# Six routing sections of 12, 12, 12, 12, 12 and 4 tiles in place of 12, 12, 12, 12, 8 and 8

**Profile.** One profiled execution on the slowest core, in us unless ns is written; L12 is line 12 of the kernel. 1 busy time (PEld: TensorE's weight loads), 2 busy tenths in 40 slices (PEclk: granted clock), 3 DMA queues, 4 the chain that ended last, 5 costly groups with the idle time before them and its releaser, 6 DMA issues.

```text
span 903.7 us, 23843 instructions
## 1 busy us (share of the span) xinstructions
PE 748.1 (83%) x8562; PEld 522.9 (58%) x8562; DVE 561.1 (62%) x2014; ACT 473.6 (52%) x1347; POOL 265.0 (29%) x284
## 2 busy tenths in 40 slices
PE   6978579867889986898978898999898988999553
PEld 3533267533778643787647786545785457855332
DVE  5866341318675677756656686777874757557544
ACT  5635254622666643656644566555765537663432
POOL 1045146054441057331045004551014430024000
PEclk9989789969899999999989799999999989999755
DMA  8732879663586673566849444381444444432000
GB/s 299 263 100 77 254 194 258 158 172 92 120 194 179 159 148 121 143 158 158 167 129 210 108 125 141 103 179 55 95 142 147 96 99 107 124 109 85 25 12 24
DMA packets 167106, 124.83 MB, mean 138 GB/s; under 512 B 119346, under 2 KB 147796, under 8 KB 166996
## 3 DMA queue, kind: packets, MB, share of 16 engines
q1 hardware_dynamic: 151076, 79.20, 36.3%
q0 software_dynamic: 14368, 41.96, 14.9%
q10 hardware_dynamic: 1552, 2.15, 0.7%
HBM read 39.90 MB, written 55.84 MB: 106 GB/s over the span
## 4 chain that ended last, share of the span: by engine, by line
PE 57%; DVE 15%; ACT 11%; issue 8%; DMA 5%; SPq 2%; another core or an unknown queue 1%; POOL 1%; DVEq 0%; ACTq 0%; POOLq 0%
PE bank L1688 54%; DMA xe<-x_slots_even 2%; ACT th L1206 2%; ACT hs_high L1214 2%; DVE taken L1507 2%; DVE pre L1510 2%; DVE hid_low L1456 2%; PE bank L1887 2%; SPq L902 2%; DVE left L1368 1%; PE bank L1822 1%; DVE o_ch L1530 1%; DVE full L1449 1%; DVE zs_low L1494 1%
## 5 line engine op out<-in xcount | busy, mean ns | idle before, releaser
L1688 PE MATMUL bank<-xe,w1e_high 128*128 128x128 f16 x1360 | 221.4, 224 | 20.7 <-DMA xe<-x_slots_even 12.8
L1688 PE MATMUL bank<-xs,w_high 128*128 128x512 f16 x512 | 171.9, 389 | 10.4 <-ACT full L1175 4.4
L1688 PE MATMUL bank<-xe,w1e_low 128*128 128x128 f16 x680 | 149.0, 223 | 0.3 <-issue 0.3
L1456 DVE TENSOR_TENSOR hid_low<-full,hid_high 128x512 f16<-128x512 f32 (+1 forms) x152 | 103.1, 678 | 68.0 <-ACT hid_high L1159 37.5
L1688 PEld LDWEIGHTS bank<-xe,w1e_high 128*128 x1360 | 119.7, 99 | 38.2 <-issue 27.4
L1206 ACT ACTIVATE th<-bank 128x64 f32<-128x64 f32 x256 | 57.1, 223 | 154.3 <-PE bank L1688 144.2
L1507 DVE SCALAR_TENSOR_TENSOR taken<-th,zq 128x64 f32<-128x64 f32 x256 | 58.3, 228 | 112.4 <-ACT th L1206 107.3
L1688 PE MATMUL bank<-hs_high,gwt_high 128*128 128x32 f16 x1024 | 80.4, 180 | 56.7 <-ACT hs_high L1214 55.5
L1688 PEld LDWEIGHTS bank<-hs_high,gwt_high 128*128 128x128 f16 x1024 | 66.9, 99 | 92.2 <-ACT hs_high L1214 80.8
L1214 ACT ACTIVATE hs_high<-pre 128x64 f16<-128x64 f32 x256 | 65.4, 255 | 86.1 <-DVE pre L1510 68.9
L1688 PE MATMUL bank<-xs,w_low 128*128 128x512 f16 x256 | 99.8, 390 | 0.0
(11 more groups left out here) (156 smaller groups left out, 1746.8 us busy)
## 6 DMA issues: line engine op xcount, KB each, us to landing
y_slots_even<-y_pair SPq DMA_DIRECT2D x41, 256.0 KB
y_slots_odd<-y_pair SPq DMA_DIRECT2D x41, 256.0 KB
x_res<-in_x_dram SPq DMA_DIRECT2D x16, 512.0 KB
out_dram<-o_tok SPq DMA_DIRECT2D x32, 256.0 KB
x_tok<-in_x_dram SPq DMA_DIRECT2D x14, 512.0 KB
x_slots_even<-zeros POOLq DMA_DIRECT2D x1, 4096.0 KB, 18.5
x_slots_odd<-zeros POOLq DMA_DIRECT2D x1, 4096.0 KB, 14.7
y_got<-in_L_cond_W1e_dram SPq DMA_DIRECT2D x4, 512.0 KB, 11.0
```

Source lines behind the costliest of these rows:

```text
L1456: dve.tensor_tensor(hid[1][:, u.i % NR, some], full32[:, u.i % 2, some], hid[0][:, u.i % NR, some], ALU.subtract).then_inc(s_lo, 1)
L1688: return pe.matmul(out_ap, w, mov, start=start, stop=stop, skip_group_check=True)
```

**Old kernel.**

- median of 3 runs: 913.74 us (901.2 to 915.03)
- the profiled execution: 905.69 us, span 903.7 us
- PE busy: 748.1 us, 83%
- DVE busy: 561.1 us, 62%
- ACT busy: 473.6 us, 52%
- POOL busy: 265.0 us, 29%
- chain that ended last: PE 57%, DVE 15%, ACT 11%, issue 8%, DMA 5%

**Computes.**

```python
# x: 32 sequences x 256 tokens x 256 channels
shared = silu(xf @ w1) * (xf @ w3) @ w2                     # hidden 512
s = sigmoid(concat([xf, tf]) @ router_W)                    # 8 experts
topk_idx = top_k(s + router_bias, 2); gates = s_sel / sum(s_sel)
routed = sum over the two chosen of gate * (gelu(xf @ W1e[e]) @ W2e[e])
x = x + (shared + routed) / 3
# then a recurrence over the 256 time steps, 32 sequences at once
gate = sigmoid(h @ Wh.T + x_t @ Wz.T + b)
h = tanh(h * (1 - alpha) + gate * x_t)
out = x + h of every step
```

**Modification.** The fifth section becomes 12 tiles and the sixth 4. Pairs stay 88 in all (16 five times and 8). The last groups are summed at units 132, 135, 138 and 151 in place of 128, 131, 148 and 151; the last one's four tiles are all summed in one unit. The clearing of the second slot buffer, issued by GpSimd after the first section's scatter, is issued at unit 9. The first section's ranks come one unit earlier. The first steps come at unit 42 in place of 40; steps 192 on begin at unit 136 in place of 132, and steps 224 on at unit 149 in place of 152. The tables are rewritten throughout; their ends are shown.

```diff
-SECTIONS = (12, 12, 12, 12, 8, 8)
+SECTIONS = (12, 12, 12, 12, 12, 4)
...
-         (EXPERT, 4, 0, 12), (SHARED, 4, 0, 8), (EXPERT, 5, 0, 12), (SHARED, 5, 0, 8))
+         (EXPERT, 4, 0, 16), (SHARED, 4, 0, 12), (EXPERT, 5, 0, 8), (SHARED, 5, 0, 4))
...
-for _q, _u in enumerate((36, 39, 42, 60, 62, 65, 83, 86, 89, 104, 107, 111, 128, 131, 148, 151)):
+for _q, _u in enumerate((37, 40, 43, 61, 64, 67, 83, 86, 89, 104, 107, 111, 132, 135, 138, 151)):
     FINISH[_q] = _u
-SUM_AT = {_q: [FINISH[_q] + 2, FINISH[_q] + 3] for _q in range(N_GROUPS) if AHEAD[_q]}
+AT_ONCE = (15,)
+SUM_AT = {_q: [FINISH[_q] + 2 - (_q in AT_ONCE), FINISH[_q] + 3 - (_q in AT_ONCE)] for _q in range(N_GROUPS) if AHEAD[_q]}
...
-RANKS_AFTER = [3, 3, 3, 4, 4, 4]
+RANKS_AFTER = [2, 3, 3, 4, 4, 4]
 NEXT_LEAD = 5
+ZERO_AT = 9
 SCATTER_AT = [[_f + _j * _a // _b for _j in range(_n)] for _n, _f, _a, _b in zip(
-    SECTIONS, (7, 17, 39, 63, 96, 117), (1, 1, 1, 1, 2, 1), (2, 1, 1, 1, 3, 1))]
+    SECTIONS, (7, 18, 39, 63, 96, 118), (1, 1, 1, 1, 2, 1), (2, 1, 1, 1, 3, 1))]
 GATHER_AT = [[_f + _j * _a // _b for _j in range(_n)] for _n, _f, _a, _b in zip(
-    SECTIONS, (32, 56, 80, 100, 124, 144), (1, 1, 1, 1, 1, 1), (2, 2, 2, 2, 2, 2))]
+    SECTIONS, (34, 58, 80, 100, 128, 148), (1, 1, 1, 1, 1, 1), (2, 2, 2, 2, 2, 2))]
...
 PE_AT = {
...
-    (152, 2): ((FILL, 56), (FILL, 57), (FILL, 58), (FILL, 59), (HIGH, 224), (STEP, 224),), (153, 1): ((HIGH, 225),),
...
+    (149, 7): ((FILL, 58), (FILL, 59), (HIGH, 224), (STEP, 224),), (150, 7): ((HIGH, 225),), (150, 9): ((STEP, 225),),
+    (150, 16): ((HIGH, 226),), (150, 17): ((STEP, 226),), (151, 6): ((HIGH, 227), (STEP, 227),),
+    (151, 12): ((HIGH, 228),), (151, 13): ((STEP, 228),), (151, 19): ((HIGH, 229),), (152, 0): ((STEP, 229),),
+    (152, 6): ((HIGH, 230),), (152, 7): ((STEP, 230), (HIGH, 231),), (152, 8): ((STEP, 231), (HIGH, 232),),
...
+            def half(first, i):
+
+                if i % 2 == 0:
+                    pool.wait_ge(s_down, first + i // 2 - DOWN_LAG)
+                else:
+                    pool.wait_ge(s_up, first + i // 2 + 1)
+
...
                     if n == 0:
                         third(SCATTER_AT[0][0], j * TOPK + k)
+                    elif n == 1:
+                        half(SCATTER_AT[1][0], j * TOPK + k)
...
-                    if n == 0:
-                        third(GATHER_AT[0][0], j * TOPK + k)
+                    if n < 2:
+                        third(GATHER_AT[n][0], j * TOPK + k)
...
-                                if not paced and n > 0 and n not in steps:
+                                if not paced and n > 1 and n not in steps:
...
-                if u.i == max(SCATTER_AT[0]):
+                if u.i == ZERO_AT:
                     clear_slots(1, 1, 0, PAIRS[1])
...
-                    if u.i == LOGITS_UNIT[n] + 1:
+                    if u.i == LOGITS_UNIT[n] + (n > 0):
                         act_sigmoid(n)
...
-                    if at == part + 5:
+                    if at == part + 3:
...
-                        if u.i == FINISH[q] + v:
+                        if u.i == FINISH[q] + (0 if q in AT_ONCE else v):
```

More of the change, by code:

```diff
@@ new lines @@
+    (42, 16): ((STEP, 1),), (43, 7): ((HIGH, 2),), (43, 8): ((STEP, 2),), (43, 15): ((HIGH, 3),),
+    (43, 16): ((STEP, 3),), (44, 6): ((HIGH, 4),), (44, 8): ((STEP, 4),), (45, 9): ((HIGH, 5),),
+    (45, 10): ((STEP, 5),), (45, 13): ((HIGH, 6),),
+    (45, 14): ((STEP, 6), (HIGH, 7), (STEP, 7), (FILL, 4), (FILL, 5), (HIGH, 8), (STEP, 8),), (46, 5): ((HIGH, 9),),
+    (46, 6): ((STEP, 9),), (46, 12): ((HIGH, 10),), (46, 13): ((STEP, 10),), (47, 5): ((HIGH, 11),),
+    (47, 6): ((STEP, 11),), (47, 12): ((HIGH, 12), (STEP, 12),), (48, 1): ((HIGH, 13),), (48, 3): ((STEP, 13),),
@@ new lines @@
+    (48, 9): ((HIGH, 14),), (48, 10): ((STEP, 14),), (49, 4): ((HIGH, 15),), (49, 5): ((STEP, 15),),
+    (49, 7): ((FILL, 6), (FILL, 7), (HIGH, 16), (STEP, 16),), (50, 6): ((HIGH, 17), (STEP, 17),),
+    (50, 12): ((HIGH, 18),), (50, 13): ((STEP, 18),), (51, 6): ((HIGH, 19),), (51, 7): ((STEP, 19),),
+    (52, 1): ((HIGH, 20),), (52, 2): ((STEP, 20),), (52, 8): ((HIGH, 21),), (52, 9): ((STEP, 21),),
+    (53, 3): ((HIGH, 22),), (53, 4): ((STEP, 22),), (53, 10): ((HIGH, 23),), (53, 11): ((STEP, 23),),
@@ new lines @@
+    (83, 7): ((HIGH, 86),), (83, 9): ((STEP, 86),), (83, 15): ((HIGH, 87),), (83, 16): ((STEP, 87),),
+    (84, 2): ((HIGH, 88),), (84, 3): ((STEP, 88),), (84, 17): ((HIGH, 89),), (85, 0): ((STEP, 89),),
+    (85, 18): ((HIGH, 90),), (85, 19): ((STEP, 90), (HIGH, 91), (STEP, 91),), (85, 20): ((HIGH, 92), (STEP, 92),),
+    (86, 3): ((HIGH, 93),), (86, 4): ((STEP, 93),), (86, 12): ((HIGH, 94),), (86, 13): ((STEP, 94),),
+    (87, 5): ((HIGH, 95),), (87, 6): ((STEP, 95),),
+    (88, 9): ((FILL, 24), (FILL, 25), (FILL, 26), (FILL, 27), (HIGH, 96), (STEP, 96),), (88, 15): ((HIGH, 97),),
@@ new lines @@
+    (88, 16): ((STEP, 97),), (89, 6): ((HIGH, 98),), (89, 8): ((STEP, 98),), (89, 15): ((HIGH, 99),),
+    (89, 16): ((STEP, 99),), (90, 6): ((HIGH, 100),), (90, 7): ((STEP, 100),), (90, 13): ((HIGH, 101), (STEP, 101),),
+    (91, 6): ((HIGH, 102),), (91, 7): ((STEP, 102),),
+    (91, 12): ((HIGH, 103), (STEP, 103), (FILL, 28), (FILL, 29), (HIGH, 104), (STEP, 104),),
+    (93, 13): ((HIGH, 105), (STEP, 105),), (94, 6): ((HIGH, 106), (STEP, 106),), (94, 12): ((HIGH, 107),),
+    (94, 13): ((STEP, 107),), (95, 6): ((HIGH, 108),), (95, 7): ((STEP, 108),), (95, 12): ((HIGH, 109), (STEP, 109),),
@@ new lines @@
+    (108, 7): ((HIGH, 139), (FILL, 36), (FILL, 37), (STEP, 139),), (108, 14): ((HIGH, 140),),
+    (108, 15): ((STEP, 140),), (109, 5): ((HIGH, 141),), (109, 6): ((STEP, 141),),
+    (109, 14): ((HIGH, 142), (STEP, 142),),
+    (109, 15): ((HIGH, 143), (STEP, 143), (FILL, 38), (FILL, 39), (HIGH, 144), (STEP, 144),),
+    (110, 1): ((HIGH, 145),), (110, 2): ((STEP, 145),), (110, 7): ((HIGH, 146),), (110, 8): ((STEP, 146),),
+    (110, 16): ((HIGH, 147),), (110, 17): ((STEP, 147),), (111, 4): ((HIGH, 148),), (111, 6): ((STEP, 148),),
@@ new lines @@
+    (111, 13): ((HIGH, 149),), (111, 14): ((STEP, 149),), (112, 0): ((HIGH, 150),), (112, 1): ((STEP, 150),),
+    (112, 8): ((HIGH, 151),), (112, 9): ((STEP, 151),),
+    (112, 13): ((FILL, 40), (FILL, 41), (HIGH, 152), (STEP, 152),), (113, 4): ((HIGH, 153),),
+    (113, 5): ((STEP, 153),), (114, 3): ((HIGH, 154),), (114, 4): ((STEP, 154),), (114, 10): ((HIGH, 155),),
+    (114, 12): ((STEP, 155), (HIGH, 156),), (114, 13): ((STEP, 156),), (115, 4): ((HIGH, 157),),
+    (115, 5): ((STEP, 157),), (115, 11): ((HIGH, 158),), (115, 12): ((STEP, 158),), (116, 4): ((HIGH, 159),),
@@ new lines @@
+    (116, 6): ((STEP, 159),), (116, 8): ((FILL, 42), (FILL, 43), (HIGH, 160), (STEP, 160),), (117, 5): ((HIGH, 161),),
+    (117, 6): ((STEP, 161),), (117, 12): ((HIGH, 162), (STEP, 162),), (118, 3): ((HIGH, 163),),
+    (118, 4): ((STEP, 163),), (118, 10): ((HIGH, 164),), (118, 11): ((STEP, 164),),
+    (118, 12): ((HIGH, 165), (STEP, 165), (HIGH, 166),), (119, 1): ((STEP, 166),), (119, 10): ((HIGH, 167),),
+    (119, 11): ((STEP, 167),), (119, 13): ((FILL, 44), (FILL, 45), (HIGH, 168), (STEP, 168),),
@@ new lines @@
+    (120, 6): ((HIGH, 169),), (120, 7): ((STEP, 169),), (120, 13): ((HIGH, 170), (STEP, 170),),
+    (121, 6): ((HIGH, 171),), (121, 7): ((STEP, 171),), (121, 12): ((HIGH, 172),), (121, 13): ((STEP, 172),),
+    (122, 6): ((HIGH, 173), (STEP, 173),), (122, 12): ((HIGH, 174),), (123, 1): ((STEP, 174),),
+    (123, 7): ((HIGH, 175),), (123, 8): ((STEP, 175),),
+    (123, 10): ((FILL, 46), (FILL, 47), (HIGH, 176), (STEP, 176),), (124, 4): ((HIGH, 177),),
+    (124, 5): ((STEP, 177),), (124, 12): ((HIGH, 178), (STEP, 178),), (125, 1): ((HIGH, 179),),
@@ new lines @@
+    (138, 16): ((HIGH, 199),), (138, 17): ((STEP, 199),),
+    (139, 3): ((HIGH, 200), (FILL, 52), (FILL, 53), (STEP, 200),), (139, 9): ((HIGH, 201),),
+    (139, 10): ((STEP, 201),), (139, 12): ((HIGH, 202),), (139, 13): ((STEP, 202),), (139, 19): ((HIGH, 203),),
+    (140, 0): ((STEP, 203),), (140, 6): ((HIGH, 204),), (140, 7): ((STEP, 204),), (140, 18): ((HIGH, 205),),
+    (140, 20): ((STEP, 205),), (141, 3): ((HIGH, 206),), (141, 4): ((STEP, 206),), (141, 16): ((HIGH, 207),),
+    (141, 17): ((STEP, 207), (FILL, 54), (FILL, 55), (HIGH, 208), (STEP, 208), (HIGH, 209),),
@@ L285 @@
[L285 to L286 removed]
+    (41, 1): ((Z, 0), (Z, 1),), (42, 2): ((GATE, 0),), (42, 3): ((STATE, 0),), (42, 4): ((GATE, 1),),
+    (42, 9): ((STATE, 1), (GATE, 2), (STATE, 2),), (43, 1): ((GATE, 3),), (43, 2): ((STATE, 3),),
+    (43, 7): ((Z, 2), (Z, 3), (GATE, 4),), (44, 2): ((STATE, 4),), (44, 7): ((GATE, 5), (STATE, 5),),
@@ new lines @@
+    (45, 1): ((GATE, 6),), (45, 2): ((STATE, 6),),
+    (45, 7): ((GATE, 7), (STATE, 7), (GATE, 8), (STATE, 8), (GATE, 9), (STATE, 9),), (46, 1): ((GATE, 10),),
+    (46, 2): ((STATE, 10),), (46, 7): ((GATE, 11), (Z, 4), (STATE, 11),), (47, 1): ((GATE, 12),),
```

(145 more changed lines are left out.)

457 lines of the change are left out of this document (132 added, 325 removed), and 22 rows, old and new, of tables (GATHER_STEP, OUT_AT, SCATTER_STEP).

**After the run.** New time over old: 0.9742, so faster.

The changed kernel takes 878.92 us (median of 10 runs) against 905.1 us for the kernel before, a ratio of 0.9742 with a 95% interval of 0.9712 to 0.9772. The ratio leaves out the slow executions of either kernel (one of 943.2 us at a granted clock of 0.73, three of 913.7 us and more), so it is not quite that of the two medians. The profiled spans are 903.7 and 878.1 us, 25.6 us apart.

The account below looks back on a forecast made before the run. The prediction took TensorE to bound the kernel while units run, and the serial recurrence steps after the last unit. From 913.7 us it took 7.4 (tail) and 5 (first expert unit), giving 901.3 us, range 888 to 913.

Parts of the forecast that it names:

- half the wait, 5 us, as won: First expert unit: moving the clearing to unit 9 wins 5 us of TensorE's 11.0 us wait for gathered tokens.
- The fear that the earlier clearing would delay the first shared units: First shared units: the clearing, now in the weight loading, delays them by 5 us; part of the slower case.
- moving routing one unit earlier and starting the recurrence two units later should cancel: Early units: routing one unit earlier and recurrence two units later offset each other, so nothing enters the sum.
- net 7.4 us off: Tail: six steps fewer save 10.9 us, a shorter border pause 2.0 more, less 5.5 us for steps among units.
- a step put among the units costs only TensorE's 0.92 us: Between the last units: a moved step costs TensorE its 12 matmuls, 0.92 us, or 5.5 us for six.
- The forecast's strongest way to a slower time: Denser steps in units 136 to 152 and delayed first shared units, 5 us each, gains halved: about 918 us.

**Why the prediction was wrong.**

The forecast was 901 us, with 888 to 913 as its range, and the kernel takes 878.9. The forecast took 12.4 us off a first median of 913.7; measured beside the changed kernel, the kernel before took 905.1, and 26.2 us came off. The direction was right and the size too small by more than half.

**The main cause is the beginning of the kernel, and the largest part of it that a run separates is the clearing of the second slot buffer.** With all of the new beginning but the old sections the kernel takes 869.67 us, 35.6 us under the 905.28 of the kernel before beside it. In the changed kernel, with only that clearing put back behind the first scatter, the time is 895.72 us in place of 878.92: 16.8 us. In the kernel before, moving the clearing alone gave 894.96 us, a ratio of 0.9844. The 4 MB clearing had been issued at 92.30 us, and the transposed loads of the first expert pairs at 93.75 us. SyncE's issues and TensorE's first matmul, before and then after:

```profile
93.75 18.06 SPq L922 DMA_TRANSPOSE xe<-x_slots_even  x5
```

```profile
90.55 6.73 SPq L935 DMA_TRANSPOSE xe<-x_slots_even  x5
...
93.88 0.28 PE L1710 MATMUL bank<-xe,w1e_high 128*128 128x128 f16 x2 [0.25 <-DMA xe<-x_slots_even]
```

The five issues take 18.06 us beside the clearing and 6.73 us without it. The DMA queues between 93 and 108 us of the kernel before (packets, MB, share of the 16 engines) tell who held the engines:

```profile
q0 software_dynamic: 1073, 4.26, 79.1%
q1 hardware_dynamic: 2433, 0.61, 19.9%
```

The clearing is GpSimd's, on q0; the loads are SyncE's, on q1. The Trainium skill, "DMA: Bandwidth & Descriptors", section "Issuing engines are not separate DMA queues", says that transfers started by different engines end up on the same 16 DMA engines and interleave. The trace agrees: q0 had 79.1% of them while q1's five loads took 18.06 us.

**The step "half the wait, 5 us, as won" had the mechanism right and the size wrong.** It was reasoned that the load must still follow the last scatter. It does, but it follows in little time: TensorE's 10.96 us wait for the first pair became 0.25 us in the changed kernel and 1.10 us with the clearing moved alone. The traces can be compared unit by unit, by VectorE's write of hid_low, one in each unit. At unit 20 the move is worth 13.0 us in the kernel before and 11.3 in the changed one. Of the 16.7 us between the last states of the changed kernel and of the one with the clearing put back, 4.4 come behind unit 132. There the same 1088 matmuls ran at a granted clock of 0.90 in place of 0.95 and kept TensorE busy 3.4 us longer. The fear that the earlier clearing would delay the first shared units did not come true: moved alone, it left unit 8 at 57.9 us (57.1 before) and unit 12 at 83.6 (84.2 before).

**The step "moving routing one unit earlier and starting the recurrence two units later should cancel" missed a gain.** The clearing is 16.8 of the beginning's 35.6 us. The other 18.8 are what the rest of it is worth together: first ranks, second scatter, first and second gather, sums and first steps. With the clearing put back behind the first scatter, putting ranks and scatter pacing back too changed nothing (896.39 for 895.72 us); with the clearing early no run tried it. The first gather moved alone is worth nothing either (ratio 1.0011). It saves 6.7 us in units 32 to 36, and 5.5 are paid back in units 40 to 44, where sums and steps had not been moved. The same is seen with clearing, ranks, first gather and scatter pacing together in the kernel before (883.49 us): its units 32 to 36 take 31.3 us for 37.6, its units 40 to 44 take 29.5 for 23.4, and unit 96 comes 2.4 us earlier than with the clearing alone. With sums and first steps moved too, units 32 to 40 take 45.9 us for 58.6, and units 40 to 44 take 24.0 for 23.4. Some of that is work put off (TensorE is busy 35.1 us for 41.4 in units 32 to 40), but by unit 96 it is done, the same 113 steps are behind, and the lead is 32.8 us. This fits a gain that takes gather, sums and steps moved together; which of them, or the second scatter and gather, gives how much of it was not separated. No step of the forecast looked at units 32 to 40, from 174 to 233 us, where TensorE was idle for 17.2 us.

**The step "net 7.4 us off" for the tail has the wrong sign.** The tail, from the last unit to the last state, was forecast to lose six steps and 12.9 us. It lost nine steps (32 to 23) and 14.5 us (63.6 to 49.1), so the number there is near in part by luck. The other half, that a step put among the units costs only TensorE's 0.92 us, does not hold. (The forecast took the third group of a step's matmuls to be as large as the other two; it has 67.1 us, which makes 0.88 us a step.) Between units 96 and 151 the changed kernel needs 21.6 us more than the same kernel with the old sections, where nine steps at that price are 8.3. Busy time grew by 10.4 us, which is near the price, and idle time by 11.2, which the price left out. The timeline of the states in the changed kernel, and then in the kernel before, shows where the steps had to wait:

```profile
698.97 0.26 ACT L1236 ACTIVATE hs_high<-pre 128x64 f16<-128x64 f32 x1 [0.55 <-DVE pre L1532]
728.60 0.26 ACT L1236 ACTIVATE hs_high<-pre 128x64 f16<-128x64 f32 x1 [0.56 <-DVE pre L1532]
```

```profile
737.83 0.26 ACT L1214 ACTIVATE hs_high<-pre 128x64 f16<-128x64 f32 x1
744.25 0.26 ACT L1214 ACTIVATE hs_high<-pre 128x64 f16<-128x64 f32 x1 [0.55 <-DVE pre L1510]
```

Steps 191 and 192 are 29.6 us apart, and were 6.4 us apart before. Step 192 is the first that needs the fifth section. With 16 pairs in place of 12 that section's gather begins at unit 128 in place of 124 and its sums at 132, so the recurrence stands while TensorE does shared units. Behind it 41 steps (192 to 232) are done before VectorE's part of the last unit, beginning at unit 136; with the old sections they are 32 (192 to 223), beginning at unit 132. TensorE's waits for hs_high from unit 96 on are 18.1 us where the old sections have 9.5. The dearest place is the last three units, which take 23.9 us with nine steps in them and 13.2 with none: at the tail's 1.82 us a step, nine steps in series are 16.4 us (an estimate), more than the three units take without them. There is also one stop of 7.83 us:

```profile
722.46 0.37 PE L1710 MATMUL bank<-ones,gb 128*128 128x256 f16 x1 [7.83 <-DVE zs_low L1516]
```

VectorE stands for 8.6 us in that stop and ScalarE for 9.3, with no releaser of this core named. GpSimd issues the fifth section's gathers up to 716.87 us, and the next sum over gathered tokens starts at 720.84. A wait for the gathered tokens would fit; no run tried it. The whole sections' change is worth plus 9.2 us (869.67 to 878.92). The forecast's strongest way to a slower time named these denser steps, with 5 us; they took that and more, but the beginning outweighed them.
